# First layer of a two-layer attention kernel: the PV sets in pairs, with the ones-matmuls next to them

## The edit

Before, a PV set stands in each odd step. Now the first layer has two PV sets in each fourth step (steps 1, 5, 9 and 13 of a batch), and none in steps 3, 7, 11 and 15. The ones-matmuls of a finished group move from step 2 of the next group to step 1, right behind the second PV set of that step. The second layer keeps its order.

```diff
@@ -66,6 +66,11 @@
+    def attended_at(t):
+        if t <= 16 * B + 1:
+            return ((t - 5) // 2, (t - 3) // 2) if t % 4 == 1 and t > 1 else ()
+        return ((t - 3) // 2,) if t % 2 == 1 else ()
...
@@ -838,9 +843,9 @@
                     scores_t(t)
                     if t + AHEAD < TOTAL:
                         scores(t + AHEAD)
-                    if t % 2 == 1 and t >= 3:
-                        attend((t - 3) // 2)
-                    if s % 8 == 2 and 0 < gg <= 2 * B:
+                    for u in attended_at(t):
+                        attend(u)
+                    if s % 8 == 1 and 0 < gg <= 2 * B:
                         total(gg - 1)
                     for args in units_at(m, s):
                         unit(*args)
```

## What the kernel has to compute

```python
def _L0_cond_ref(x, mask, Wq, Wo):
    q = jnp.transpose(x, (0, 2, 1)) @ Wq.T
    qh = q.reshape(B, T, NH, dk).transpose(0, 2, 1, 3)
    scores = scale * jnp.einsum('bhqd,bhkd->bhqk', qh, qh)
    logits = (scores * cmask + (1.0 - cmask) * NEG) * rmask
    attn = jax.nn.softmax(logits, axis=-1)
    ctx = jnp.einsum('bhqk,bhkd->bhqd', attn, qh)
    ...
    out = ctx @ Wo.T
...
x = x + _L0_cond_ref(x, cond_2048, L0_cond_Wq, L0_cond_Wo)
x = x + _L1_cond_ref(x, cond_2048, L1_cond_Wq, L1_cond_Wk, L1_cond_Wv, L1_cond_b)
```

## Baseline

| | before |
|---|---|
| time, median of 3 runs (lowest, highest) | 1565.21 us (1565.0, 1573.47) |
| profiled execution: its own time, span | 1566.32 us, 1564.5 us |
| TensorE matmuls busy | 1397.0 us, 89% |
| VectorE busy | 1137.0 us, 73% |
| ScalarE busy | 956.5 us, 61% |
| GpSimd busy | 751.5 us, 48% |
| 400 to 600 us, in the first layer: TensorE, VectorE, ScalarE busy | 191.50, 147.38, 116.29 us of 200 |
| 900 to 1200 us, in the second layer: the same | 271.75, 230.46, 206.69 us of 300 |

### Its profile

One profiled execution on the slowest core, in us unless ns is written; L12 is line 12 of the kernel. 1 busy time (PEld: TensorE's weight loads), 2 busy tenths in 40 slices (PEclk: granted clock), 3 DMA queues, 4 the chain that ended last, 5 costly groups with the idle time before them and its releaser, 6 DMA issues.

```text
span 1564.5 us, 22690 instructions
## 1 busy us (share of the span) xinstructions
PE 1397.0 (89%) x7872; PEld 609.8 (39%) x7872; DVE 1137.0 (73%) x1265; ACT 956.5 (61%) x1089; POOL 751.5 (48%) x524
## 2 busy tenths in 40 slices
PE   3799999999999999989989989988999899899874
PEld 2454444444444445433333333333333333333321
DVE  5687767777777777768777777767887777777781
ACT  2265556555555554546667667666776667677664
POOL 7555555555666564524344434534443543445212
PEclk9999999999999999989999999999999999999898
DMA  6334445555554544343443344344334433433402
GB/s 188 126 115 147 148 148 159 156 156 161 163 151 150 148 147 122 114 131 94 130 118 108 115 132 129 96 125 132 109 116 145 130 103 123 127 96 101 138 25 70
DMA packets 157298, 199.03 MB, mean 127 GB/s; under 512 B 62496, under 2 KB 63904, under 8 KB 157120
## 3 DMA queue, kind: packets, MB, share of 16 engines
q1 hardware_dynamic: 130752, 194.43, 40.6%
q10 hardware_dynamic: 26432, 3.15, 1.4%
HBM read 76.42 MB, written 19.66 MB: 61 GB/s over the span
## 4 chain that ended last, share of the span: by engine, by line
PE 56%; DMA 15%; DVE 9%; ACT 7%; issue 5%; SPq 4%; POOL 1%; ACTq 0%; POOLq 0%; DVEq 0%
PE ctx_bank L809 16%; PE pair L793 16%; PE misc L753 11%; PE pair L776 10%; DMA q_tile<-max_rows 8%; ACT probs L554 6%; DVE row_max L639 4%; DMA resid<-in_x 4%; DVE acc_y L659 4%; SPq L256 2%; PE misc L820 1%; DMA inv_rows<-inv_flat 1%; PE misc L822 1%; ACT v L524 1%; DMA inv_sum<-inv_rows 1%
## 5 line engine op out<-in xcount | busy, mean ns | idle before, releaser
L639 DVE TENSOR_REDUCE row_max<-pair 128x2 f32<-128x1024 f32 x768 | 928.0, 1217 | 272.6 <-PE pair L776 269.1
L554 ACT ACTIVATE probs<-pair 128x1024 f32<-128x1024 f32 x768 | 783.2, 1026 | 540.2 <-PE pair L793 513.5
L793 PE MATMUL pair<-q_tile,k_tile 64*128 64x512 f32 (+1 forms) x1536 | 444.3, 480 | 53.1 <-DMA q_tile<-max_rows 34.8
L776 PE MATMUL pair<-k_tile,q_tile 64*128 64x512 f32 (+1 forms) x1536 | 380.5, 414 | 52.6 <-ACT probs L554 47.4
L809 PE MATMUL ctx_bank<-probs,v 128*32 128x512 f32 x3072 | 416.1, 614 | 4.9 <-ACT ctx_sb L563 3.1
L793 PEld LDWEIGHTS pair<-q_tile,k_tile 64*128 64x128 f32 (+1 forms) x1536 | 179.0, 188 | 492.3 <-issue 293.8
L442 POOL TENSOR_TENSOR ctx_sb<-ctx_sb,inv_sum 128x512 f32<-128x512 f32 x64 | 81.9, 1280 | 422.0 <-DMA inv_sum<-inv_rows 414.7
L776 PEld LDWEIGHTS pair<-k_tile,q_tile 64*128 64x128 f32 (+1 forms) x1536 | 195.4, 191 | 117.4 <-ACT probs L554 80.7
L431 POOL TENSOR_TENSOR acc_y<-probs 128x1024 f32<-128x1024 f32 x64 | 151.2, 2385 | 13.1 <-ACT probs L554 11.4
L440 POOL TENSOR_TENSOR context<-ctx_sb,inv_sum 128x512 f32<-128x512 f32 x32 | 41.1, 1285 | 215.8 <-issue 107.3
L809 PEld LDWEIGHTS ctx_bank<-probs,v 128*32 128x32 f32 x3072 | 61.4, 108 | 138.6 <-issue 131.9
(11 more groups left out here) (64 smaller groups left out, 1036.7 us busy)
## 6 DMA issues: line engine op xcount, KB each, us to landing
q_tile<-hi_q SPq DMA_DIRECT2D x96, 256.0 KB
k_tile<-hi_k SPq DMA_DIRECT2D x96, 256.0 KB
inv_sum<-inv_rows SPq DMA_DIRECT2D x96, 256.0 KB
q_tile<-lo_q SPq DMA_DIRECT2D x48, 256.0 KB
k_tile<-lo_k SPq DMA_DIRECT2D x48, 256.0 KB
x_tile<-in_x SPq DMA_DIRECT2D x16, 512.0 KB, 5.4
mask_b<-in_mask SPq DMA_DIRECT2D x32, 256.0 KB, 5.9
k_tile<-hi_q SPq DMA_DIRECT2D x32, 256.0 KB
```

Of the source, the lines that this page charges most:

```text
L554: act.activation(probs[:, t % RING], pair[t_tenancy(t) % 3][:, :], ACT.Exp, scale=SCALE[layer(m)]).then_inc(exp_done, 1)
L639: dve.tensor_reduce(dst, pair[s_tenancy(t) % 3][:, :], AX.X, ALU.max).then_inc(reduce_done, 1)
L776: done = pe.matmul(bank[:, j], q_tile[rows, par, slot, c * P:(c + 1) * P], k_tile[rows, par, slot], start=True, stop=True)
L793: done = pe.matmul(bank[:, j], k_tile[rows, par, slot, c * P:(c + 1) * P], q_tile[rows, par, slot], start=True, stop=True)
```

## On the chip

Run time went up by 1.2%.

The changed kernel takes 1588.75 us (median of 4 runs, 1581.81 to 1591.97) against 1569.34 us for the kernel before in the same comparison (4 runs, 1565.0 to 1573.67). The ratio is 1.0118, with a 95% interval of 1.0066 to 1.0169: slower, by about 18 us. The profiled execution took 1581.81 us, with a span of 1580.0 us, 15.5 us longer than the one before.

A forecast was written before the change was run, and what follows sets the result against it. The prediction took TensorE to set the first layer's pace, its matmuls nearly without a gap. Joins -31, wait for V's copy +13 and bare steps +32 gave +14 us, about 1579; it predicted 1578 us, range 1555 to 1600.

The forecast's parts named there:

- Slower, by about 14 us: Whole kernel: the forecast sum of joins, V-copy wait and bare steps, +14 us; slower by over 1% had chance 0.42.
- the two likeliest outcomes: Whole kernel's time against the kernel before: within 1%, chance 0.46, and slower by over 1%, chance 0.42.
- The wait for the copy of V, 13 us: First layer, ones-matmuls right behind PV sets: TensorE idles 1.0 us for ScalarE's V copy in 13 batches, 13 us.
- The joins, 31 us saved: First layer, ten separate blocks per batch become four: 6 x 0.32 us x 16 batches, about 31 us saved.
- The bare steps, 32 us lost: First layer, steps 2, 3, 7, 10, 11, 15: exponential uncovered, 0.5 us in four of six per batch, 32 us.
- The way to the other side: Strongest rival, first layer: PSUM buffers run ahead, only V copy costs, about 1547 us; faster by over 1%, chance 0.12.

## Afterwards

### Why the prediction was right, and where it was off

**The main cause.** The change is slower because the ones-matmuls now stand in TensorE's queue right behind the PV sets, and in 13 of the 16 batches they need a bank that ScalarE frees by copying V, into a tile that those same PV sets are still reading. Between them lay a step of scores; now TensorE idles for 1.22 us at twelve of these turns and 1.51 us at one, 16.1 us in total against 1.2 us before. With a fourth V tile, which lets ScalarE copy earlier, and every instruction in the same order, the wait was gone and the kernel took 1.0006 of the time before (0.9975 to 1.0036), where the changed kernel took 1.0118 (1.0066 to 1.0169). A batch fell from 39.34 to 37.94 us, 37.85 being that of the kernel before. With the ones-matmuls moved alone, and the PV sets single, the same wait came in (16.2 us) and the kernel took 1.0062 of the time before (1.0035 to 1.0088).

**Slower, by about 14 us: the direction was right, the size near.** The prediction was 1578 us, 13 us above the 1565 us that it started from, with a range of 1555 to 1600; 1588.75 us were measured. The ratio, 1.0118, is worth 18 us, and the first layer by itself grew by 20 us in the trace. The ratio lies just above the 1% that parted the two likeliest outcomes, and its interval reaches below it.

**The wait for the copy of V, 13 us: right in kind, too small.** It was sized by the step of scores that no longer covers the copy, 1.0 us in each of 13 batches. The fourth V tile gave back 1.40 us per batch, and 1.44 us in the four steps where the wait stands, so 18 to 19 us. The term left out that with nothing in between TensorE pays the whole way: 0.13 us from the end of the PV sets to the copy, 1.04 us of copy and 0.05 us from there, 1.22 us together. The other 0.18 us are the overlap with the PV set ahead: a set that needs no wait starts 0.86 to 0.88 us after the one before it, and that one ends only 1.04 us after its start. (The prediction read the turn at 445 us, where the copy starts 0.43 us after the PV set; that turn is the exception of the 13.) The Trainium skill, in Perfetto Trace Analysis, section Optimization Strategy, says that the same gap repeating on the engine that should be saturated can mean that there is not enough SBUF or PSUM for the next tile. This trace agrees: the gap stood 13 times, and one more tile in SBUF took it away.

**The joins, 31 us saved: right as a local price, not as a gain.** The starts in the traces bear out the 0.3 us: median 0.97 us from a PV set to scores in the changed kernel and 1.00 before, against 0.88 us from one PV set to the next; 0.56 us from scores to a PV set against 0.47 us to other scores; 0.57 us between the first two pairs of scores behind a set, against 0.45 us behind the projection of Q. The Trainium skill, in TensorEngine Tiling, section Key Properties, says that a change of the tiling mode drains TensorE; the distances agree, at about 0.1 us on the way in and 0.1 us on the way out. The third 0.1 us, between the first two pairs of scores, need not belong to the mode: it is 0.55 us behind the transposes for V too, which use no column tiles. But with the wait for V out of the way the pairs were still no faster than single sets (37.94 against 37.86 us per batch), so none of the 31 us reached the end.

**The bare steps, 32 us lost: the sum holds, the reason was too narrow.** Steps without a block behind their scores were to make the next scores wait for the exponential, 0.5 us in four of six such steps per batch. The waits came in behind exactly these six steps. Counted from `scores_t` to `scores`, with four V tiles, they made `scores` 0.16 to 0.36 us later behind five of the six and 0.68 us behind the other than it was with a shorter exponential: 2.1 us per batch, 34 us in 16 batches, against 1.9 us per batch that the joins save. (The 16.2 us that the profile puts down to the exponential are only the idle part, after the modelled end of the matmuls before.) That the sum met the forecast so nearly is luck: neither the 0.5 us, from a row of the second layer, nor the four of six had a source in the first. And it is not a price that a faster ScalarE would save. When the exponential was cut to 0.60 us by leaving out half of its columns, the waits for it went and the wait for VectorE's maximum grew from 9.6 to 27.5 us; the batch stayed at 38.10 us, where 37.94 was that of the same order with the full exponential.

What took its place shows in two spots. In steps 2 to 4 and 10 to 12, `scores_t` needs the bank that the maximum of two steps before frees, and the way there takes 2.5 us with either exponential; this is the ring of three pairs of PSUM banks, which lets TensorE run no further ahead. In steps 15 and 0, TensorE meets a VectorE that is late with its maxima after the output projection: what was gained earlier (1.3 us in steps 4, 8 and 12) was lost there again (1.15 us). Neither a longer ring nor a lighter VectorE was tried, so it stays open whether either would let the joins pay.

**The way to the other side** was that PSUM buffers run ahead during the blocks, so that the bare steps wait for nothing. The traces show the opposite: only TensorE fills the banks, so during a block they run empty. VectorE was idle for 2.81 us before the maximum behind one such block, and the scores of the second step behind it waited again.

### What to carry to other kernels

Before a piece of work is moved up against another in an engine's queue, look for a chain between the two that goes through a third engine: here PV set, V tile, copy, bank, ones-matmuls. What stood between them was cover, and a queue in order cannot step past a wait; either leave the cover, or take the dependence away with one more buffer.

Gathering like work into long blocks saves time at their edges (0.3 us for each block here), but it also gathers the gaps of the engines that are fed in between. Here, with a ring of three pairs of banks, the steps left bare gave the saving back: 37.94 us per batch for pairs and 37.86 for single sets. So count such a saving only after asking what the engine would wait for in the steps left bare; whether a longer ring changes this was not tried.

A profile can show one of two waits and hide the other: behind the `scores` that waited for the exponential, `scores_t` showed no idle time, though its bank had come free only 0.05 us before. Before a wait is counted as a price, look at when the next buffer comes free.

### What the runs showed that was not expected

Shortening the exponential from 1.03 to 0.60 us in most of the first layer took about 100 us off ScalarE's busy time (946.8 to 846.3 us in the changed order with four V tiles) and changed the time in neither order (1.0017 and 1.0007). The wait for the exponential, the largest of TensorE's in the changed order, brought no time back when it was removed.

All eight kernels share a meeting point in the first layer: `scores_t` of step 1 starts 0.05 or 0.06 us after VectorE's maximum of step 15 in all twelve batches. It fits with this that a delay of TensorE earlier in the batch did not cost its full length: with the ones-matmuls moved alone steps 1 to 4 grew by 1.32 us and the batch by 0.54 us. A kernel with less work for VectorE there was not run.
